# Transposing P of the second unit of twenty pairs by DMA from ScalarE's queue, in a fused attention and feed-forward block

## What was changed

For pairs 9 to 28, P of the second unit is transposed by a DMA, issued by ScalarE on its own queue, from `pex` to a new buffer `ptd`. The DMA stands in ScalarE's program in the next pair's even half-step, ahead of the first exps there, and behind waits for the scaled P and for the `av_pair` before. TensorE's eight transposes of these units and VectorE's copies of the bank go away; `av_pair` reads the second unit from `ptd` and waits for the DMA. An exp that writes the same quarter of `pex` again waits for the DMA and no longer for the transposes. VectorE's reciprocals are moved ahead of the addition of the output projection to the residual (`z1_half`).

```diff
@@ -32,7 +32,7 @@
     "tr_mm", "tr_out", "b6_mm", "b6_out", "b7_mm", "b7_out", "sc_mm", "av_mm", "av_out",
     "mx", "ex", "rc", "psc", "xb", "bn", "mv", "lnv", "rs", "nw", "nrm", "nrmb",
     "h_mm", "gelu", "y_mm", "z2", "rt_mm", "rt_sb", "rtt_mm", "rsm", "rex", "p7", "nmr",
-    "x1id", "xb2", "bn2", "mv2", "lnv2", "rs2", "nrm2",
+    "ptd0", "ptd1", "x1id", "xb2", "bn2", "mv2", "lnv2", "rs2", "nrm2",
 ) + tuple(f"wq{j}" for j in range(8)) + tuple(f"wk{j}" for j in range(8)) \
   + tuple(f"wv{n}" for n in range(4)) + tuple(f"wo{n}" for n in range(4)) \
   + tuple(f"xt{b}{n}" for b in range(2) for n in range(4)) \
@@ -60,12 +60,25 @@
     return (s + 1, r // 2) if 1 <= s <= 2 and r in (0, 2, 4, 6) else None
 
 
+PT_DMA = range(9, 29)
+
+
+def by_dma(u):
+
+    return u % 2 == 1 and u // 2 in PT_DMA
+
+
+def ptd_at(g):
+
+    return g // 2 - PT_DMA[0] // 2 + (0 if g % 2 < PT_DMA[0] % 2 else 1)
+
+
 TR_USERS = []
 B6_USERS = []
 B7_USERS = []
 for i in range(HS):
     g, odd = divmod(i, 2)
-    if i >= 6:
+    if i >= 6 and not by_dma(i - 6):
         TR_USERS.append(("t", i - 6))
     if not odd:
         if g < NP:
@@ -153,6 +166,7 @@
     vtok = at("vtok", [128, 4096], BF16, offset=a_h + 24576)
     pex = at("pex", [128, 4096], BF16, offset=a_w2)
     pts = at("pts", [128, 2048], BF16, offset=a_w2 + 8192)
+    ptd = at("ptd", [128, 1024], BF16, offset=a_w2 + 16384)
     lams = at("lams", [128, 1024], F32, offset=a_w2 + 12288)
     lamq = at("lamq", [128, 2048], BF16, offset=a_w2 + 20480)
     sel = at("sel", [128, 1024], BF16, offset=a_w2 + 24576)
@@ -565,7 +579,11 @@
 
         def av_pair(g):
             n = g // 4
-            e.wait_ge(sem["tr_out"], TR_AT[("t", 2 * g + 1)])
+            if g in PT_DMA:
+                e.wait_ge(sem["tr_out"], TR_AT[("t", 2 * g)])
+                e.wait_ge(sem[f"ptd{g % 2}"], 16 * ptd_at(g))
+            else:
+                e.wait_ge(sem["tr_out"], TR_AT[("t", 2 * g + 1)])
             if g:
                 e.wait_ge(sem["av_out"], g)
             e.wait_ge(sem["b6_out"], B6_AT[("v", 4 * n + 3 if n else 3 * (g // 2))])
@@ -573,8 +591,11 @@
                 for kb in range(2):
                     for hh in range(2):
                         o = (n % 2) * 2048 + (2 * c + kb) * 512 + (g % 4) * 128 + hh * 64
-                        i = mm(ap(av_ps, 512, 64, 64 * hh, c * 256, (1, 256)), vtok[:, o:o + 64],
-                               pts[:, c * 1024 + (hh * 2 + kb) * 256:c * 1024 + (hh * 2 + kb) * 256 + 256],
+                        if c and g in PT_DMA:
+                            p = ap(ptd, 1024, 128, 0, hh * 512 + kb * 128, (256, 2), (1, 128))
+                        else:
+                            p = pts[:, c * 1024 + (hh * 2 + kb) * 256:c * 1024 + (hh * 2 + kb) * 256 + 256]
+                        i = mm(ap(av_ps, 512, 64, 64 * hh, c * 256, (1, 256)), vtok[:, o:o + 64], p,
                                kb == 0, kb == 1)
             i.then_inc(sem["av_mm"], 1)
 
@@ -650,7 +671,7 @@
             if 0 <= u < NU and not odd:
                 score_pair(u // 2)
             first = odd and i not in WO_BY_HS and i - 1 not in X1_BY_HS
-            if first and 0 <= u - 2 < NU:
+            if first and 0 <= u - 2 < NU and not by_dma(u - 2):
                 p_transpose(u - 2)
             if not odd and 0 < g < NP:
                 lam_rows(g)
@@ -661,7 +682,7 @@
                     v_unit(0)
                 if g + 1 < NP:
                     v_unit(g + 1)
-            if not first and 0 <= u - 2 < NU:
+            if not first and 0 <= u - 2 < NU and not by_dma(u - 2):
                 p_transpose(u - 2)
             if not odd and 0 < g < NP:
                 k_unit(g)
@@ -726,10 +747,15 @@
                 rstd_rows(e, LN1_BY_HS[i])
             if not odd and 0 < g < NP:
                 lam_out(e, g)
+            if not odd and u // 2 - 1 in PT_DMA:
+                pt_dma(e, u // 2 - 1)
             if 0 <= u < NU:
                 e.wait_ge(sem["mx"], u + 1)
                 if u >= 4:
-                    e.wait_ge(sem["tr_mm"], TR_AT[("t", u - 4)])
+                    if by_dma(u - 4):
+                        e.wait_ge(sem[f"ptd{(u - 4) // 2 % 2}"], 16 * ptd_at((u - 4) // 2))
+                    else:
+                        e.wait_ge(sem["tr_mm"], TR_AT[("t", u - 4)])
                 if u >= 2:
                     e.wait_ge(sem["rc"], u - 1)
                 exp_part(e, u, 0)
@@ -806,6 +832,14 @@
         e.activation(hT[:, f * 512:f * 512 + 512], sc_ps[:, (n % 4) * 512:(n % 4) * 512 + 512], AF.Gelu,
                      bias=cst[:, f:f + 1], scale=1.0).then_inc(sem["gelu"], 1)
 
+    def pt_dma(e, g):
+
+        u = 2 * g + 1
+        e.wait_ge(sem["psc"], u + 1)
+        e.wait_ge(sem["av_mm"], g)
+        e.dma_start_transpose(ptd[:, :].rearrange("p (a q) -> p a q", a=8),
+                              pex[:, (u % 4) * 1024:(u % 4) * 1024 + 1024]).then_inc(sem[f"ptd{g % 2}"], 16)
+
     def exp_part(e, u, j):
         b = (u % 2) * 4 + j
         return e.activation(pex[:, (u % 4) * 1024 + j * 256:(u % 4) * 1024 + j * 256 + 256],
@@ -875,7 +909,7 @@
             if 0 <= u < NU and not odd:
                 row_max(e, u)
                 row_max(e, u + 1)
-            if 0 <= u - 2 < NU:
+            if 0 <= u - 2 < NU and not by_dma(u - 2):
                 v = u - 2
                 e.wait_ge(sem["tr_mm"], TR_AT[("t", v)])
                 if v >= 2:
@@ -886,13 +920,13 @@
                     k_out(e, g)
             elif g < 3:
                 lam_split(e, g + 1)
-            if i in WO_BY_HS:
-                z1_half(e, WO_BY_HS[i])
             if 0 <= u < NU:
                 e.wait_ge(sem["ex"], u + 1)
                 if u >= 2:
                     e.wait_ge(sem["psc"], u - 1)
                 e.reciprocal(rr[:, (u % 2) * 4:(u % 2) * 4 + 4], sm[:, (u % 2) * 4:(u % 2) * 4 + 4]).then_inc(sem["rc"], 1)
+            if i in WO_BY_HS:
+                z1_half(e, WO_BY_HS[i])
             if i in WO_BY_HS:
                 z1_stats(e, WO_BY_HS[i])
             if i in X1_BY_HS:
```

## What the kernel has to compute

```python
def layernorm(x):                      # eps 1e-5
    return (x - x.mean(-1)) / sqrt(x.var(-1) + 1e-5)

# per batch element: x [2048, 1024], 16 heads of 64, 8 chunks of 256 tokens
q, k, v = split(x @ Wqkv.T)            # by heads and chunks
lam = sigmoid(relu(log(pos + 1) @ Wl1.T + bl1) @ Wl2.T + bl2)   # per head and position
scores = (q @ k.T) * 64 ** -0.5        # inside a chunk, 256 x 256
P = softmax(scores * lam, axis=-1)
x = layernorm(x + (P @ v) @ Wout.T + bout)
probs = softmax(x @ Wr.T)              # 8 experts, only the last one's FFN is used
y = (gelu(x @ W1[7] + b1[7]) @ W2[7] + b2[7]) * probs[:, 7:8]
out = layernorm(x + y)
```

## Baseline

| | before |
| --- | --- |
| time, median of 3 runs | 793.08 us (792.8 to 793.97) |
| the profiled execution's own time | 793.18 us |
| its span on the slowest core | 791.6 us |
| busy: TensorE | 766.8 us (97%) |
| busy: ScalarE | 336.0 us (42%) |
| busy: VectorE | 329.7 us (42%) |
| busy: GpSimd | 214.6 us (27%) |
| chain that ended last | TensorE 93%, VectorE 2%, ScalarE 2%, issue 2%, DMA 1% |

### One profiled run, no edit

How to read it: one execution, slowest core, us unless ns; L and a number is a source line. 1 busy time by engine, 2 the same in 40 slices (tenths; PEclk the granted TensorE clock), 3 DMA queues, 4 the chain that set the end, 5 groups by cost and what they waited for, 6 DMA issues and landing times.

```text
span 791.6 us, 13358 instructions; the slowest of 8 cores (787.9 to 791.6 us)
## 1 busy us (share of the span) xinstructions
PE 766.8 (97%) x4354; PEld 366.6 (46%) x4354; DVE 329.7 (42%) x633; ACT 336.0 (42%) x849; POOL 214.6 (27%) x395
## 2 busy tenths in 40 slices
PE   7989999999999996899999999999999999999996
PEld 1445555555555553444444444444444444444442
DVE  3466656666666667145235410044400154200333
ACT  4388777766767776422320043401134200334110
POOL 8044876666666666340000000000000000000000
PEclk8999999999999999999999999999999999999998
DMA  9999796588666569978922210011200013100021
GB/s 161 167 163 182 123 146 109 108 129 137 113 116 119 97 107 242 265 129 223 280 88 83 77 54 1 1 53 55 82 24 1 1 56 104 55 0 1 27 80 53
DMA packets 28722, 79.40 MB, mean 100 GB/s; under 512 B 3440, under 2 KB 3568, under 8 KB 27504
## 3 DMA queue, kind: packets, MB, share of 16 engines
q0 software_dynamic: 14688, 28.84, 26.9%
q1 hardware_dynamic: 13968, 49.71, 20.4%
HBM read 90.60 MB, written 30.41 MB: 153 GB/s over the span
## 4 chain that ended last, share of the span: by engine, by line
PE 93%; DVE 2%; ACT 2%; issue 2%; DMA 1%; DVEq 0%; SPq 0%; ACTq 0%
PE b_ps L400 41%; PE sc_ps L400 30%; PE av_ps L400 9%; PE tr_ps L400 7%; PE tr_ps L563 3%; DMA xring<-xt 1%; ACT pex L811 1%; PE tr_ps L417 1%; DVE nm L916 0%; DVE pts L883 0%; DVE bns L960 0%; ACT qT L825 0%; ACT L811 0%; DVE x1T L992 0%; ACT x1bf L786 0%
## 5 line engine op out<-in xcount | busy, mean ns | idle before, releaser
L400 PE MATMUL sc_ps<-x1T,w1r 128*128 128x512 bf16 x768 | 168.7, 379 | 0.0
L806 ACT ACTIVATE hT<-sc_ps,cst_sb 128x512 bf16<-128x512 f32 x128 | 87.8, 687 | 175.8 <-PE sc_ps L400 175.8
L357 POOL TENSOR_SCALAR pex<-pex,rr 128x256 bf16<-128x256 bf16 x256 | 118.1, 475 | 120.3 <-DVE rr L895 120.0
L400 PE MATMUL b_ps<-xT,wqkvT 128*128 128x512 bf16 x512 | 123.3, 384 | 3.5 <-DVE xT L866 3.5
L811 ACT ACTIVATE pex<-sc_ps,nm 128x256 bf16<-128x256 f32 x256 | 118.0, 485 | 15.3 <-DVE nm L916 14.0
L400 PEld LDWEIGHTS sc_ps<-x1T,w1r 128*128 128x128 bf16 x768 | 74.7, 98 | 89.5 <-issue 0.5
L400 PE MATMUL b_ps<-w2sb,hT 128*128 128x512 bf16 x512 | 111.8, 379 | 0.0
L1018 DVE SCALAR_TENSOR_TENSOR xres<-bbc,p,xres 128x1024 f32<-128x1024 f32 x16 | 20.5, 1279 | 154.9 <-ACT xres L855 154.9
L916 DVE TENSOR_REDUCE nm<-sc_ps 128x4 f32<-128x1024 f32 x64 | 74.9, 1212 | 11.2 <-PE sc_ps L400 11.2
L400 PEld LDWEIGHTS b_ps<-w2sb,hT 128*128 128x128 bf16 x512 | 50.2, 98 | 60.3
L400 PEld LDWEIGHTS b_ps<-xT,wqkvT 128*128 128x128 bf16 x512 | 48.9, 99 | 55.1 <-issue 8.0
(11 more groups left out here) (109 smaller groups left out, 638.5 us busy)
## 6 DMA issues: line engine op xcount, KB each, us to landing
w1img<-w POOLq DMA_DIRECT2D x32, 256.0 KB, 5.6
xres<-z1d SPq DMA_DIRECT2D x16, 512.0 KB, 3.9
out<-xres SPq DMA_DIRECT2D x32, 256.0 KB, 2.4
w1r<-w1img SPq DMA_DIRECT2D x3, 2048.0 KB, 22.6
xring<-x SPq DMA_DIRECT2D x10, 512.0 KB, 6.5
z1d<-xring SPq DMA_DIRECT2D x10, 512.0 KB, 5.3
w2img<-w POOLq DMA_DIRECT2D x20, 256.0 KB, 5.1
w2sb<-w2img SPq DMA_DIRECT2D x5, 1024.0 KB, 13.0
```

The costliest lines, as they stand in the source:

```text
L357: k = e.tensor_scalar(q, q, rr[:, (u % 2) * 4 + j:(u % 2) * 4 + j + 1], 1.0, ALU.mult, ALU.mult)
L400: return e.matmul(out, lhsT, rhs, start=start, stop=stop, skip_group_check=True)
L806: e.activation(hT[:, f * 512:f * 512 + 512], sc_ps[:, (n % 4) * 512:(n % 4) * 512 + 512], AF.Gelu, bias=cst[:, f:f + 1], scale=1.0).then_i ...
```

## Timing with the edit

The edit cost 3.2% of the run time.

The changed kernel takes 818.1 and 820.9 us, against 793.5 us (median) for the kernel before: a ratio of 1.0325, with an interval of 1.0293 to 1.0356. It is 3% slower, some 26 us. (Two more runs of it, 837.6 and 855.1 us, were disturbed on one die and are left out.) The profiled execution is the one of 818.1 us.

A forecast was written before the change was run, and what follows sets the result against it. The prediction took TensorE to bound the kernel where the change acts. From 793.1 us it took 12.2 us of transposes and added 4 us given back, 784.9 us; it forecast 785.0 us, range 778.5 to 800.0 us.

The forecast's parts named there:

- TensorE sets the pace, so what is taken from it is gained: On TensorE where the change acts: busy 49.72 and 49.98 of 50 us, so the transposes removed are all on the path.
- Eight transposes are 0.61 us, so 12.2 us are saved: On TensorE: eight transposes, 0.61 us, go in each of 20 pairs, saving 20 x 0.61 = 12.2 us.
- The wait for the scaled P costs little: On ScalarE, ahead of the issue: scaling ends at 190.97 us and the first exp began at 191.08 anyway.
- The DMA has some 6.0 us, the nearest plain transfer takes 5.6, so TensorE waits now and then: Before the product with V: DMA has some 6.0 us, a 256 KB transfer lands in 5.6, so occasional TensorE waits.
- ScalarE has 13 to 16 of 50 us to spare, so the issue pushes back some exps, and with the waits 4 us are given back: On ScalarE: some 13 to 16 us spare in 50; pushed-back exps and TensorE's waits give back 4 of 12.2 us.
- The strongest way to the other side: a landing of 7.1 us in every pair, and 803 us: Transposing DMA takes 7.1 us, TensorE waits 1.1 us in 20 pairs, about 803 us; slower by over 0.2%: chance 0.27.

## Afterwards

### Why the prediction was wrong

The measured outcome is 26 us slower, with 785.0 us forecast and a range of 778.5 to 800.0 us that did not hold it. The main cause: the DMAs gave TensorE two new waits, and they cost far more than the transposes had. TensorE waited 13.5 us in four places for a transposing DMA that landed late, and 8.0 us in nine places for ScalarE's copy of Q out of a PSUM bank that TensorE's next projection needs; the issue of the DMA, which stands ahead of that copy in ScalarE's program, had pushed it back. Each cause was taken away alone, and then both together. The change itself, with the DMAs issued by ScalarE, took 1.0325 of the time before; with the DMAs issued by SyncE it took 1.0152; with the transfers of the FFN weight images, which run on the same DMA engines, cut to a quarter 1.0065; with both 0.9951.

1. *TensorE sets the pace, so what is taken from it is gained.* Right in the main. With the transposes left out and no DMA put in their place the kernel took 787.8 us, 0.9919 of the time before.
2. *Eight transposes are 0.61 us, so 12.2 us are saved.* This term was too large. The row's 0.61 us is the time from the first start to the last end, and the next matmuls overlap its tail: they began 0.45 us after the transposes. Without the transposes the twenty pairs took 8.7 us less, 0.44 us each, and 6.3 us of that reached the end. Successive starts on the busy engine give the price, not the length of a group.
3. *The wait for the scaled P costs little.* Right: in the pair at 190 us the scaling was done at 192.43 us, and ScalarE came to the issue at 193.71. With a ScalarE copy in the DMA's place, behind the same waits, the copy waited for the scaling 1.9 us in all of the twenty pairs.
4. *The DMA has some 6.0 us, the nearest plain transfer takes 5.6, so TensorE waits now and then.* This step failed on the spread. The median landing was indeed 5.8 us, but five of the twenty took 7.2 to 14.5 us, and one of them alone held TensorE for 7.6 us. The granted clock, at the full level before, fell to the lower one during that wait and stayed there for 10.2 us, 6 of them behind the wait's end. Two more drops, of 3.4 us each, came soon behind the waits of 2.75 and 2.19 us for the DMA. A median says little of twenty landings of which each can stop the engine, with the DMA engines 0.66 to 0.79 busy before the change. The landing is long because of the sharing: with the image transfers cut to a quarter the median was 3.9 us and the worst 7.3, and TensorE waited for none. The Trainium skill, "DMA: Bandwidth & Descriptors", section "Issuing engines are not separate DMA queues", says that DMAs of ScalarE, SyncE and GpSimd end on the same 16 engines and interleave. These landings agree with it: a queue of ScalarE's own did not keep the DMA clear of GpSimd's traffic.
5. *ScalarE has 13 to 16 of 50 us to spare, so the issue pushes back some exps, and with the waits 4 us are given back.* This is the step that the forecast failed on most plainly, beside the fourth. The issue had no duration in the sum. It held ScalarE for 1.25 to 2.65 us each, 28.7 us over the twenty, and at a place with little to spare: ahead of the first exps, with the copy of Q behind them and TensorE's next projection behind that. ScalarE's idle time lay elsewhere in the pair: between the products with V of pairs 8 and 28 of the kernel before it idled 55.8 us, and 27.2 us of these were waits for TensorE's product with V. With no DMA at all, a ScalarE copy of 1.05 us at that place cost 7.2 us above the 787.8 us of the kernel without transposes and DMAs; with the DMAs issued there but not read, 19 us. Given back were not 4 us but 819.5 - 787.8 = 32 us, with 819.5 the mean of the two runs of the change. The Trainium skill, "DMA: Bandwidth & Descriptors", section "Issuing engines are not separate DMA queues", also says that the time of an issue is usually small next to the DMA. Here 1.27 us stood against a landing of 5.8 us (medians), and it was not small for the engine that issues.
6. *The strongest way to the other side: a landing of 7.1 us in every pair, and 803 us.* The right direction with half of the reason; the 7.1 us were supposed, not read from a row. Most pairs did not wait at all; a few waited long, and the hold of ScalarE was missing from it. Issued by SyncE, with late landing alone, the kernel took 806 us.

How the 32 us divide between the two causes is known only roughly, since the causes act on each other. What they do to TensorE can be read from two traces with practically the same matmuls between the products with V of pairs 8 and 28 (1198 and 1197 records). The change took 209.1 us there, and the kernel with both causes taken away 180.9 us. TensorE idled 24.3 us against 3.9, and 21.5 us of the 24.3 are the two waits. It was busy 184.8 us against 177.1: 13.0 us of its work ran at half the clock, which by itself is some 6.5 us (an estimate from these figures).

### What to carry to other kernels

A transfer that replaces work of the busiest engine has to be priced with the slow ones among its landings in that stage's traffic, not by the median alone, because every one that comes too late stops the engine. The issue itself is work of the engine that issues: look at what stands behind it on that engine and whose wait ends there, and give it to an engine with nothing urgent behind it. An engine's idle share does not tell whether there is time to spare at the place where the new work goes.

### What the runs showed of the hardware

- The issue of a transposing DMA of 128 x 1024 bf16 from SBUF to SBUF held the queue of ScalarE for 1.23 to 3.0 us, and SyncE's for 1.22 to 2.4 us (on the slowest core of each run). The plain transfers that SyncE issued in the changed kernel took mostly 0.32 to 0.33 us to issue.
- Such a DMA is cut small: 21,120 packets for twenty, 1,056 each, of 5.25 MB / 21,120 = 249 bytes. They took 5.1% of 816.5 us on the 16 engines, 41.6 us, so 126 GB/s while busy; SyncE's queue moved 49.71 MB in 18.2%, 148.6 us, 335 GB/s. These times hold what the sharing of the engines costs: with the image transfers cut to a quarter the twenty DMAs took 3.8% of 798.8 us, 30.4 us, so 173 GB/s, and SyncE's queue 19.2%, 153.4 us, 324 GB/s. The Trainium skill, "Advanced Engine Details and Errata", section "X-Bar Transpose (TRN2)", has transposing DMAs as fast as regular ones; in this case's busy time by queue they are not, with whole images or with cut ones.
